# A layer of selective scans on Trainium2: which engine makes the product by C in steps 31, 45, 47 and 63

**Profile.** The page is one execution under the profiler, slowest core; times in us unless marked ns, Lnnn a source line. Parts: engine busy times, 40 slices in busy tenths (PEclk is TensorE's granted clock), DMA queues, the critical chain, the costliest instruction groups (busy, mean ns, idle before and its releaser), DMA issues.

```text
span 330.7 us, 4443 instructions; the slowest of 8 cores (326.0 to 330.7 us)
## 1 busy us (share of the span) xinstructions
PE 283.1 (86%) x1487; PEld 229.0 (69%) x1487; DVE 270.6 (82%) x330; ACT 225.4 (68%) x518; POOL 267.7 (81%) x174
## 2 busy tenths in 40 slices
PE   7899698699869599959689999487999799899895
PEld 7776436588746488847478787366888588677674
DVE  1488796989999999999979989999999577244773
ACT  5477759897787976859798658886598017445670
POOL 5690699999999989999999999999999809510263
PEclk9999959799999699999799999879999799999999
DMA  6964990404124041212404153240440000000100
GB/s 178 293 227 76 264 222 27 128 0 133 34 93 128 0 129 53 78 43 87 128 0 129 22 117 105 77 128 3 138 104 0 0 2 0 2 0 0 51 1 34
DMA packets 10194, 26.70 MB, mean 81 GB/s; under 512 B 1205, under 2 KB 3640, under 8 KB 10042
## 3 DMA queue, kind: packets, MB, share of 16 engines
q1 hardware_dynamic: 10166, 26.41, 28.6%
q10 hardware_dynamic: 4, 0.00, 0.0%
HBM read 25.75 MB, written 0.66 MB: 80 GB/s over the span
## 4 chain that ended last, share of the span: by engine, by line
DVE 25%; PE 19%; ACT 18%; POOL 17%; issue 11%; DMA 8%; SPq 0%; DVEq 0%; POOLq 0%; ACTq 0%
DVE decay_ps L1505 10%; POOL h L596 10%; ACT decay_ps L851 7%; DVE h L1505 6%; POOL h L608 5%; PE y_ps L1173 4%; DMA bc_all<-bc_scratch 4%; PE decay_ps L1271 3%; DMA bc_scratch<-bc_raw 3%; PE work_ps L1187 2%; DVE xi L1489 2%; DMA h<-wmod_dram 2%; DVE h L1518 2%; ACT L737 2%; ACT dt L822 1%
## 5 line engine op out<-in xcount | busy, mean ns | idle before, releaser
L596 POOL TENSOR_TENSOR h<-u,bc_all 128x1024 f32<-128x1024 f32 x63 | 147.1, 2357 | 11.7 <-DVE h L1718 10.2
L1173 PE MATMUL y_ps<-h,ident 128*128 128x256 f32 x512 | 125.6, 396 | 11.8 <-POOL h L608 8.5
L1173 PEld LDWEIGHTS y_ps<-h,ident 128*128 128x128 f32 x512 | 99.5, 200 | 28.8 <-POOL h L608 10.1
L851 ACT ACTIVATE decay_ps<-dt,neg_a 128x255 f32<-128x255 f32 x256 | 105.7, 459 | 2.7 <-DVE h L1505 2.6
L1505 DVE TENSOR_TENSOR_SCAN decay_ps<-decay_ps,h 128x1024 f32<-128x1024 f32 x36 | 82.2, 2284 | 4.9 <-ACT decay_ps L851 4.2
L608 POOL TENSOR_TENSOR h<-h,bc_all 128x1024 f32<-128x1024 f32 x28 | 66.8, 2390 | 0.0
L1505 DVE TENSOR_TENSOR_SCAN h<-decay_ps,h 128x1024 f32<-128x1024 f32 x28 | 63.8, 2280 | 3.0 <-ACT decay_ps L851 2.9
L1518 DVE TENSOR_TENSOR h<-decay_ps,bc_all 128x1024 f32<-128x1024 f32 x36 | 44.1, 1224 | 3.1 <-DMA bc_all<-bc_scratch 0.8
L640 POOL TENSOR_TENSOR h<-first_picked,h 128x512 bf16<-128x512 f32 x8 | 10.6, 1348 | 29.6 <-ACT h L913 29.6
L849 ACT ACTIVATE decay_ps<-zeros 128x4 f32<-128x4 f32 x40 | 6.9, 173 | 36.2 <-DVE h L1518 35.7
L1104 PE MATMUL work_ps<-h_t,in_w_sb 128*128 128x256 f32 x112 | 25.9, 380 | 0.6 <-ACT h_t L758 0.6
(11 more groups left out here) (190 smaller groups left out, 366.4 us busy)
## 6 DMA issues: line engine op xcount, KB each, us to landing
bc_all<-bc_scratch SPq DMA_DIRECT2D x32, 512.0 KB, 5.6
in_w_sb<-in_w_dram SPq DMA_DIRECT2D x4, 512.0 KB, 12.5
h<-wmod_dram SPq DMA_DIRECT2D x1, 1024.0 KB, 14.4
out_w_sb<-out_w_dram SPq DMA_DIRECT2D x1, 1024.0 KB
xproj_sb<-xproj_dram SPq DMA_DIRECT2D x1, 640.0 KB, 12.2
x_buf<-x_dram SPq DMA_DIRECT2D x2, 256.0 KB, 6.6
h<-wmod_dram SPq DMA_DIRECT2D x1, 512.0 KB, 6.6
dt_w_sb<-dt_w_dram SPq DMA_DIRECT2D x1, 512.0 KB, 12.5
```

What stands on the lines that cost most here:

```text
L596: pool.tensor_tensor(states(s), u[d][:, j:j + 1, :].broadcast_to([P, SQ, T]), b_all[:, q % 2], ALU.mult).then_inc(w_done, 1)
L851: last = act.activation(decay_ps[:, k % 2, i, lo:hi], dt[d][:, j, lo:hi], ACT.Exp, scale=neg_a[:, d, j, SQ * q + i:SQ * q + i + 1])
L1173: last = pe.matmul(y_ps[:, j, :], ident[:], states(s)[:, i, :], start=False, stop=(q == NQ - 1 and i == SQ - 1), skip_group_check=True)
```

**Starting point.**

- time, median of 3 runs (lowest): 330.89 us (330.68)
- the profiled execution: its own time, span of its slowest core: 332.47 us, 330.7 us
- spans of the eight cores: 326.0 to 330.7 us
- busy, TensorE (PE): 283.1 us, 86%
- busy, VectorE (DVE): 270.6 us, 82%
- busy, GpSimd (POOL): 267.7 us, 81%
- busy, ScalarE (ACT): 225.4 us, 68%
- the chain that ended last: DVE 25%, PE 19%, ACT 18%, POOL 17%, issue 11%, DMA 8%
- scans on VectorE (line 1505), all 64: 82.2 + 63.8 us
- u times B on GpSimd (line 596), 63: 147.1 us, 2357 ns each
- product by C on GpSimd (line 608), 28: 66.8 us, 2390 ns each
- product by C on VectorE (line 1518), 36: 44.1 us, 1224 ns each

**Computes.**

```python
def _selective_scan(xi, dt, Bm, Cm, A, D):
    def step(h, inp):
        dt_t, B_t, C_t, x_t = inp
        dA = jnp.exp(dt_t[..., None] * A)
        h = dA * h + (dt_t * x_t)[..., None] * B_t[:, None, :]
        y = jnp.einsum('bds,bs->bd', h, C_t)
        return (h, y)
    ...
    return jnp.swapaxes(ys, 0, 1) + xi * D
...
fwd = _mamba(h, ...)
bwd = _mamba(jnp.flip(h, 1), ...)
r = fwd + jnp.flip(bwd, 1) + h
```

**Modification.** The list of odd steps whose product VectorE makes goes from four entries to six. Steps 31, 47 and 63, the last ones of the second, third and fourth unit, come in, and step 45 goes out, so that GpSimd makes its product. Every wait that counts products follows the list by itself (`by_pool`, `products_by`). VectorE then makes 38 products and GpSimd 26.

```diff
-BY_VECTOR = (21, 41, 45, 55)
+BY_VECTOR = (21, 31, 41, 47, 55, 63)
```

**Estimate beforehand.** The prediction took GpSimd's full stream to set when the tail begins: step 59's sum and the tail come 2.3 us sooner, 330.9 - 2.3 = 328.6 us. It forecast 328.7 us, between 327.3 and 331.2.

**Effect.** Run time went up by 0.94%.

| | before | changed |
|---|---|---|
| median | 331.31 us | 334.87 us |
| lowest | 330.68 us | 334.59 us |
| ratio changed to before, 95% interval | | 1.0094 [1.0067, 1.0122] |
| products by C, GpSimd / VectorE | 28 / 36 | 26 / 38 |

The kernel became slower by 0.9%, about 3.1 us. That is inside 2%, but clear of the measurement's uncertainty, and on the other side of what was forecast. One of four executions of each kernel, the profiled one of the changed kernel among them, was slow (some cores over 1% longer, at a lower granted clock); the ratios and intervals in this document leave such executions out and the medians don't, which is why the medians above differ by 3.6 us.

What follows compares the result with a forecast made beforehand.

Steps and rivals of the forecast that it cites:

- GpSimd sets the pace: From about 117 to 263 us GpSimd has no idle time; relieved, it reaches step 59's product about 2.35 us sooner.
- VectorE's first added 1.22 us: Step 31's product on VectorE adds 1.22 us and pushes back the third unit's scans, also through ScalarE.
- a hole of 0.82 us: VectorE's idle time before a product waiting for its C; takes up most of step 31's 1.22 us.
- Step 45 against step 47: Exchange of these two products between VectorE and GpSimd: nothing net for VectorE.
- Step 63 costs nothing: Step 63's product adds 1.22 us to VectorE after the scans, where 1.8 us were to spare before the tail.
- TensorE's idle time of 2.3 us before step 59's sum: TensorE waits there for GpSimd's product; the sum could start at 256.3 instead of 258.63 us, the tail moving with it.
- The stated way to the other side: If VectorE rather than GpSimd sets the pace, both added products, 2 x 1.22 us, lie on the path: 333.3 us.

Runs made afterwards that it cites:

- the kernel with TensorE kept busy: Against the kernel with only step 31's product moved to VectorE: twelve matmuls of zeros added in TensorE's idle time before step 35's dt projection; 333.57 us, ratio to before 1.0048.

**Why the prediction was wrong.**

It forecast 328.7 us (range 327.3 to 331.2); measured were 334.87 us, a ratio of 1.0094 [1.0067, 1.0122] to the kernel before. The main cause: the products added to VectorE lie on the path that sets the end, and what GpSimd is spared brings nothing. With the same division of steps but the three added products (steps 31, 47 and 63) left out on VectorE, the kernel took 331.44 us, a ratio of 0.9994 [0.9983, 1.0006], against 1.0094 with them. Moving step 31 alone already made it 1.9 us slower (1.0057 [1.0041, 1.0074]).

The mean span of the eight cores divides the loss. It grows by 3.4 us with the whole change, by 1.4 us with step 31 alone and by 0.7 us with only step 45 exchanged for 47, and giving step 63 back to GpSimd takes 1.7 us off the changed kernel; the three parts add up to 3.7 us.

Point by point. In each step GpSimd makes u times B, VectorE scans ("scan 46" is the scan of step 46), VectorE or GpSimd multiplies by C, and TensorE sums; the tail is what follows step 63. Lateness is counted from scan 30 against core 1 of the kernel before.

- **GpSimd sets the pace, because its timeline has no idle time and TensorE waits for it. This was the step that failed.** A full timeline does not make an engine the limit. GpSimd needs the norm statistics (`r_var`) that VectorE makes after scans 43 and 44, and in the kernel before it arrived at the second of them just as they were ready. On core 7, where the prediction read GpSimd's timeline as full, a wait of 0.18 us for them stands in it. Once spared a product of 2.35 us, GpSimd waited 0.85 and 1.36 us there on core 1, and 0.73 and 0.51 us earlier for ScalarE and TensorE. Step 59's product, forecast 2.35 us sooner, started 1.96 us later.
- **VectorE's first added 1.22 us are mostly taken up by a hole of 0.82 us, in which it waited for a load of C.** The hole was that of one core; core 6 had 0.27 us of it and the other six none. On core 1 the 1.13 us at scan 33 were still 1.14 us at scan 46. ScalarE, which can only fill a decay buffer once VectorE has read it, handed the delay on.
- **Step 45 against step 47 costs VectorE nothing.** It cost VectorE 1.28 us. VectorE's time saved at 45 became a wait of 1.36 us before scan 46, because GpSimd makes u times B for that step behind the same statistics. With this exchange alone, scan 46 waited 1.34 us and scan 48 was 1.41 us late; the kernel's time, 1.0010 [0.9998, 1.0023], shows no clear loss, since a spare before the tail took up half, but the mean core span is 0.7 us longer.
- **Step 63 costs nothing, as VectorE has 1.8 us to spare before the tail.** That was again the figure of core 7; core 1 had 0.57 us there, core 5 none, and the delays ahead of it used this up. With step 63's product given back to GpSimd the way from scan 63 to the end was 1.28 us shorter on core 1 (69.71 against 70.99 us) and the mean core span 1.66 us shorter; the medians were 333.73 and 334.87 us, with overlapping intervals.
- **TensorE's idle time of 2.3 us before step 59's sum would go, and the tail with it would come sooner.** The idle time shrank (1.62 to 0.37 us on core 1), but since TensorE's earlier work came later.
- The stated way to the other side, both added products on the path and 333.3 us, was the right mechanism, but it lay outside the stated range, and at 2.44 us it was too small. Its sum lacked the 1.28 us of step 47 and 0.8 us between scans 48 and 54; the spare before the tail took up about as much as step 63's product cost.
- On some cores TensorE adds a further loss. With 31 alone moved, TensorE's idle time before a projection was 4.35 us on core 1 (1.74 us before; 3.2 us on five other cores), its granted clock fell to 0.50 (1.2 GHz), and scan 38 came 2.2 to 2.4 us late instead of 1.2 us on five of eight cores. Matmuls of zeros in that idle time removed this on all eight, but no time was gained by it beyond the uncertainty (1.0048 against 1.0057). In the changed kernel core 2 shows scan 38 late by 2.4 us, and it has the longest span of the first die (332.9 us).

The 0.8 us between scans 48 and 54 come in two parts, which only traces show. TensorE stood idle 5.13 us (3.85 us before the change) waiting for ScalarE, its granted clock was 0.50 in the work behind (0.55 before), and so ScalarE waited 0.95 us instead of 0.75 us for a transpose, and scan 52 0.64 us for ScalarE (net 0.3 us, as the work ahead of it was shorter). GpSimd then waited 0.78 us for the sum between the two transposes, and the VectorE subtraction after that took 2.73 us instead of 1.16 us (net 0.5 us, as idle time behind it went; see the last section). TensorE (two transposes) and ScalarE, core 1, changed and before:

```profile
215.20 0.66 PE L1201 MATMUL work_ps<-ident,late 128*128 128x128 f32 x2 [5.13 <-ACT late L870]
...
219.07 0.63 PE L1201 MATMUL work_ps<-ident,late 128*128 128x128 f32 x2
...
219.74 0.81 ACT L885 ACTIVATE h_t<-work_ps,mod_cols 128x128 f32<-128x128 f32 x2 [0.95 <-PE work_ps L1201]
```

```profile
211.72 0.41 PE L1201 MATMUL work_ps<-ident,late 128*128 128x128 f32 x2 [3.85 <-ACT late L870]
...
215.29 0.48 PE L1201 MATMUL work_ps<-ident,late 128*128 128x128 f32 x2
...
215.80 0.81 ACT L885 ACTIVATE h_t<-work_ps,mod_cols 128x128 f32<-128x128 f32 x2 [0.75 <-PE work_ps L1201]
```

With the exchange of 45 for 47 alone the same 0.8 us stand on seven of eight cores, with 31 alone on none, so they come with the exchange. No run filled TensorE's idle time there, so the chain behind it is read from the traces and not shown; cores 0, 3, 5 and 7 of the kernel before have the wait of 0.95 us too.

With the added products left out and 45 kept on VectorE, so that GpSimd has less to do behind the statistics as well, the ratio was 0.9984 [0.9965, 1.0002]: there GpSimd waited 2.04 us for TensorE to free a state buffer. No run in which GpSimd was relieved became measurably faster.

**What to carry to other kernels.**

An engine whose timeline has no gaps may still be held by another: before paying for its relief, look for the first instruction in its stream that needs the engine that pays, and see how early it could start. Where two engines hand data back and forth, work moved from one to the other needs slack on the one that receives it. Here that slack was 1.8 us on the slowest core and 0.6 us or less on five others, so read the small holes on several cores, not on the slowest alone. Work taken out or moved can also lengthen TensorE's idle time, and then its clock must be read as well.

**What the runs showed of the hardware.**

- **Two engines, one port.** VectorE's subtraction of `h2_rest` has both inputs in SBUF. In the changed kernel it started at 229.23 us, while a GpSimd product ran from 229.06 to 231.41 us, and ended at 231.96 us, 0.55 us after GpSimd. In the kernel before it started at 225.47 us and ended at 226.63 us, 0.56 us after GpSimd's u times B had ended at 226.07 us. With the products left out and 45 kept, it started at 227.31 us in a GpSimd product of 227.16 to 229.51 us, and ended at 230.06 us, again 0.55 us later. So it ends 0.55 us after the GpSimd instruction that runs when it starts; it did so in 121 of the 128 subtractions of this kind on all cores of the eight traces, with durations from 0.70 to 2.84 us by phase alone. GpSimd's next instruction then takes 2.80 us instead of 2.35 (it does in the first of the traces above, 2.79 us, from 231.38 us on). Where the subtraction started less than 0.05 us before GpSimd's instruction ended, it was held through the next one too in three cases of four, and took 2.87 to 2.90 us. The products by C, with one input in PSUM, took 1.22 to 1.23 us throughout. The Trainium skill, "SBUF — State Buffer", section "Who interferes with whom", says that a VectorE instruction with two SBUF inputs contends with a GpSimd instruction that reads SBUF, and one with at most one SBUF input, outside VectorE's two-port modes, does not; the traces agree, with these numbers.
- **TensorE's clock after idle time.** Before the same projection, on core 1, an idle time of 4.35 us was followed by a granted clock of 0.50 (1.2 GHz) and a sum of 3.62 us, and one of 1.74 us by a clock of 1.00 (2.4 GHz) and a sum of 1.89 us. The length of the idle time alone does not tell how long the clock stays down: 3.2 us on five cores of the kernel before gave sums of 2.44 to 3.50 us, and 4.35 us on core 5 with 31 moved gave 2.46 us. Before the sum of step 59, 2.34 us of idle time on core 7 of the kernel before were followed by a clock of 0.77 in the sum, and 2.36 us on core 4 of the kernel with TensorE kept busy by 1.00. The Trainium skill, "TensorE: Matmul & The Clock Gate", section "HAM oscillation — how this bites in real kernels", describes waits between bursts of matmuls after which the clock is at half rate; the trace agrees.
